# Fewer filler matmuls ahead of the first transposes and ahead of the first query product

### Which function is being tuned?

```python
def block(x, ...):                       # L0, and again as L3
    shortcut = x
    y = _ln(x, ln1_g, ln1_b)             # the first norm
    y = pad_to_28x28(y)                  # four windows of 14 x 14
    qkv = windows(y) @ qkv_w + qkv_b     # the query product is the first third
    q, k, v = heads(qkv)                 # 12 heads of 16
    attn = q * 16 ** -0.5 @ k.T + rel_h(q) + rel_w(q)
    out = softmax(attn) @ v
    x = shortcut + (out @ proj_w + proj_b)
    y2 = _ln(x, ln2_g, ln2_b)
    return x + gelu(y2 @ mlp_w1 + mlp_b1) @ mlp_w2 + mlp_b2

x = block(x, L0)
x = x + bottleneck(layernorm(x))         # L1
x = x + softshrink_mixer(rfft2(x))       # L2
x = block(x, L3)
```

### Which lines change?

The opening fillers are eleven in place of sixteen. Between the transposes of the first norm and the query product of the first block stand two in place of three; the same place of the last block (L3) keeps its three.

```diff
@@ front_pe
             def front_pe(pe):
                 for t in range(TILES):
                     N1.transposes_pe(pe, t)
-                keep_warm(3, REL_BANKS[1])
+                keep_warm(2 if first else 3, REL_BANKS[1])
                 N1.wait_saved(pe)
                 pe.wait_ge(qkv_loaded, 16 * len(qkv_loads))
@@ the program of TensorE
                 pe.wait_ge(idle_set, 1)
-                keep_warm(16, 5)
+                keep_warm(11, 5)
                 pe.wait_ge(start_loaded, 16)
```

### Where does the old version spend its time?

How to read it: one execution, slowest core, us unless ns; L and a number is a source line. 1 busy time by engine, 2 the same in 40 slices (tenths; PEclk the granted TensorE clock), 3 DMA queues, 4 the chain that set the end, 5 groups by cost and what they waited for, 6 DMA issues and landing times.

```text
span 135.5 us, 3426 instructions; the slowest of 8 cores (134.1 to 135.5 us)
## 1 busy us (share of the span) xinstructions
PE 128.3 (95%) x1344; PEld 105.8 (78%) x1344; DVE 73.1 (54%) x239; ACT 78.3 (58%) x235; POOL 23.4 (17%) x52
## 2 busy tenths in 40 slices
PE   6999999999999979998999999999989999998992
PEld 6987977576868869996778897888766767787991
DVE  6511867997877570044301471558898797473002
ACT  4557088599669337261526018639689696816420
POOL 8026400100000059307200003600010000003000
PEclk9999999999999999999999999999999999999999
DMA  4659940000007860398100000000000000000001
GB/s 93 144 91 105 219 126 9 5 0 0 5 0 139 209 189 15 63 192 230 37 0 5 0 0 0 5 0 5 0 7 0 0 5 0 5 0 0 5 0 58
DMA packets 5544, 6.66 MB, mean 49 GB/s; under 512 B 552, under 2 KB 4264, under 8 KB 5528
## 3 DMA queue, kind: packets, MB, share of 16 engines
q1 hardware_dynamic: 5384, 6.34, 21.9%
q10 hardware_dynamic: 144, 0.10, 0.3%
HBM read 6.24 MB, written 0.20 MB: 47 GB/s over the span
## 4 chain that ended last, share of the span: by engine, by line
PE 82%; DVE 14%; issue 1%; POOL 1%; POOLq 0%
PE ps L167 12%; PE ps L542 10%; PE ps L516 10%; PE ps L655 8%; PE ps L434 6%; PE ps L483 6%; PE ps L648 5%; PE ps L562 4%; PE ps L595 3%; DVE neg_max L772 2%; PE ps L527 2%; DVE probs L778 2%; DVE q_img L731 2%; DVE x_n L224 2%; PE ps L450 2%; PE ps L460 2%
## 5 line engine op out<-in xcount | busy, mean ns | idle before, releaser
L853 ACT ACTIVATE probs<-ps,neg_max 112x196 f32<-112x196 f32 (+1 forms) x62 | 26.2, 438 | 9.1 <-DVE neg_max L772 8.8
L167 PE MATMUL ps<-idle_operand 128*128 128x128 f32 x166 | 24.2, 301 | 1.1 <-DVE idle_operand L1157 1.1
L167 PEld LDWEIGHTS ps<-idle_operand 128*128 128x128 f32 x166 | 22.7, 215 | 1.7 <-DVE idle_operand L1157 1.1
L772 DVE TENSOR_REDUCE neg_max<-ps 112x2 f32<-112x392 f32 (+2 forms) x32 | 17.4, 549 | 5.1 <-PE ps L516 2.9
L516 PE MATMUL ps<-L_k_win,q_img 124*112 124x196 f32 x96 | 19.8, 335 | 0.4 <-issue 0.4
L542 PE MATMUL ps<-constants_and_vectors,probs 112*98 112x112 f32 (+1 forms) x124 | 18.1, 270 | 1.1 <-DVE probs L778 1.1
L542 PEld LDWEIGHTS ps<-constants_and_vectors,probs 112*98 112x98 f32 (+1 forms) x124 | 11.8, 127 | 7.3 <-DVE probs L778 4.7
L778 DVE TENSOR_SCALAR probs<-probs,inv 112x196 f32<-112x196 f32 (+1 forms) x62 | 17.0, 316 | 0.1
L516 PEld LDWEIGHTS ps<-L_k_win,q_img 124*112 124x112 f32 x96 | 14.8, 176 | 2.4 <-issue 2.4
L853 ACT ACTIVATION_READ_ACCUMULATOR probs<-ps,neg_max 112x1 f32 (+1 forms) x62 | 13.3, 215 | 0.0
L359 ACT COPY probsT<-ps 98x448 f32<-98x448 f32 (+1 forms) x24 | 13.2, 556 | 0.2
(11 more groups left out here) (108 smaller groups left out, 185.9 us busy)
## 6 DMA issues: line engine op xcount, KB each, us to landing
L_w<-in_L_conv_mlp_w SPq DMA_DIRECT2D x4, 576.0 KB, 8.6
L_w_qkv<-in_L_conv_qkv_w SPq DMA_DIRECT2D x2, 432.0 KB, 6.6
L_w_proj<-in_L_proj SPq DMA_DIRECT2D x2, 288.0 KB, 6.5
vectors_along_channels<-in_along SPq DMA_DIRECT2D x1, 384.0 KB, 5.0
L_k_win<-in_key_onehot SPq DMA_DIRECT2D x4, 85.8 KB
L_rel_pos<-in_L_rel_pos SPq DMA_DIRECT2D x12, 24.5 KB, 2.2
dft<-in_dft SPq DMA_DIRECT2D x1, 288.0 KB, 5.8
idft<-in_idft SPq DMA_DIRECT2D x1, 288.0 KB, 6.6
```

What stands on the lines that cost most here:

```text
L167: nc.tensor.matmul(ps[:, bank, 0:128], idle[:, :], idle[:, :], start=True, stop=True)
L772: nc.vector.tensor_reduce(neg_max[0:q, s % RING, 0:n], S[s % 3][0:q, 0:n, :], AXX, ALU.max, negate=True).then_inc(max_done, 1)
L853: ex = nc.scalar.activation(probs[0:q, s % RING, t, :], S[s % 3][0:q, t, :], ACT.Exp, bias=neg_max[0:q, s % RING, t:t + 1], accum_out=sums ...
```

### How fast was the old version?

| what | value |
|---|---|
| time, median of 3 runs | 137.24 us (137.16 to 137.34) |
| the profiled execution's own time | 137.28 us |
| its span, slowest core (core 0) | 135.5 us |
| spans of cores 0 to 3 | 135.5, 134.9, 135.4, 135.3 us |
| spans of cores 4 to 7 | 134.2, 134.5, 134.5, 134.1 us |
| TensorE busy, share of the span | 128.3 us, 95% |
| fillers on the chain that ended last | 12% of the span |
| core 0: second tile of the normalised tokens written | 4.94 to 5.32 us |
| core 0: ScalarE's wait for the constants ends | 5.31 us |
| core 0: transposes of the first norm, first start | 7.55 us |
| core 0: save by ScalarE | 8.19 us, lasts 0.56 us |
| core 0: save by VectorE | 8.27 us, lasts 0.54 us |
| core 0: query weights (432 KB) | issued at 1.66 us, 5.0 us to landing |

### What happened to the run time?

Change in run time: -0.78%.

| changed kernel | time, us (median) | kernel before beside it, us | ratio, 95% interval |
|---|---|---|---|
| first measurement | 136.14 | 137.29 | 0.9922 [0.9908, 0.9936] |
| second measurement | 136.50 | 137.24 | 0.9940 [0.9919, 0.9961] |
| third measurement | 136.07 | 137.32 | 0.9914 [0.9900, 0.9927] |

The changed kernel is 0.6 to 0.9% faster. The first trace of it came from a disturbed execution of 309.39 us, so the trace of the third measurement (an execution of 136.09 us) is read here.

The account below looks back on a forecast made before the run. The prediction took TensorE as the bound almost throughout, held at the start only by its own fillers. Query product 1.5 us earlier, 0.1 us allowed for transfers, written as 137.24 - 1.35 = 135.9 us; range 135.3 to 136.9.

Parts of the forecast that it names:

- The fillers, not inputs, held TensorE: Opening on core 0: sixteen fillers hold TensorE for 6.66 us; constants land at 5.31 us, normalised tokens are written at 5.32.
- The gain reaches the end: Whole span: core 4's query product starts 1.26 us before core 0's, and its span is 134.2 us against 135.5.
- Where the query product would start: First block on a slow core: query product at about 7.4 us, 1.5 us earlier than 8.91 us.
- The spacing of the passes: Opening fillers at the slow clock: one pass costs 0.21 us, though it lasts 421 ns.
- The 22 passes: Eleven opening fillers, two passes each: end at about 1.05 + 4.7 = 5.75 us, behind the inputs.
- the time of the transposes: First norm, before the clock rises: 0.44 us times 421/275 is 0.67 us, so they end at 6.45 us.
- The rest up to the query product: Behind the transposes: saves end at about 7.15 us, two fillers at 7.3, query weights come at 6.7 to 7.1.
- The last sum: Whole kernel: 0.1 us allowed for transfers behind the gain, then 137.24 - 1.35 = 135.9 us.
- Cores with an early clock: Core 4: normalised tokens set a new limit, gain only about 0.7 us, to 133.5 us, below core 0 at 134.1.
- Which cores are slow: Across cores: core 0 taken as one of the slow ones, span 135.5 us, against core 4 with 134.2 us.
- The clock stays low: Rival, query, key and relative products: 421/275 of their durations over 5 us more, costs 1.7 us, about 137.6 us; slower 0.09.

### Why was the prediction right, and where a term was off?

The forecast was 135.9 us with a range of 135.3 to 136.9 and faster as the likely side; measured were 136.14, 136.50 and 136.07 us against 137.2 to 137.3 us.

**Main cause.** The kernel became faster because TensorE reaches the transposes of the first norm earlier, and with them the query product. On the slowest core the query product started at 7.73 us in place of 8.91, and the span fell by the same 1.2 us, to 134.3 us. With eleven opening fillers alone, and three behind the transposes as before, the ratio was 0.9942 [0.9924, 0.9960], beside 0.9940 for both parts in the same comparison. With the one filler behind the transposes taken away alone it was 1.0006 [0.9996, 1.0015]. So the opening carries the gain, and the second edit brought nothing that these runs can see.

**The fillers, not inputs, held TensorE: right.** On the slowest core of the kernel before, the normalised tokens were written at 5.32 us and the transposes started at 7.55 us. On the slowest core of the changed kernel they start at 5.91 us, right behind the last filler.

**The gain reaches the end: right.** The span of a core is the start of its query product plus 126.5 to 126.6 us: 8.91 and 135.5, 7.65 and 134.2 before; 7.73 and 134.3, 7.00 and 133.6 after. The exceptions are cores whose value bias lands late.

**Where the query product would start: mis-sized.** The forecast had it at 7.4 us on a core with a late clock; it was 7.73 us. The spacing of the passes was right: at the low clock they start 0.21 us apart. Two terms were too small. The 22 passes were forecast to be over at 5.75 us, and the transposes started at 5.91 us, since the very first pass holds the next one for 0.38 us and not for 0.21. And the time of the transposes was scaled by 421/275, the ratio of the durations of single passes. Passes overlap, so a run of them goes by the spacing of their starts, 0.21 us at the low clock and 0.11 us at the high one: from their first start to their last end the transposes took 1.06 us in place of 0.60, and were over at 6.97 us in place of the forecast 6.45. The rest up to the query product took 0.75 us in place of the forecast 0.95, because the two fillers behind the transposes came at the rise of the clock and were over (7.41 us) before VectorE's save (7.63 us). The two small terms were short by 0.52 us together; that 0.2 us of it cancelled against the third was luck, and 0.33 us was left.

**The last sum.** 1.5 us less the 0.1 us allowed for transfers is 1.4 us, and the forecast took off 1.35, which makes 0.05 us. The forecast for the slowest span was 134.1 us; it was 134.3 us.

**Cores with an early clock: gain too large, and wrong in the limit.** The forecast had core 4's gain cut to 0.7 us, to 133.5 us, by the normalised tokens. Cores 4 to 7, the early ones before, took 134.1 to 134.5 us; the five fastest after (cores 0, 2, 4, 5 and 6) took 133.6 to 134.0 us, 0.5 us less, and core 4 itself 134.0 us. What held several of them was the query weights: on core 4 of the changed kernel the save of VectorE was done at 6.58 us and the weights came at 7.31 us, so that the query product started at 7.44 us.

**Which cores are slow: not the same ones each time.** The forecast reckoned core 0 as one of the slow cores and core 4 as an early one. With sixteen opening fillers, cores 0, 2 and 3 had the late clock in one traced execution and cores 1, 5 and 7 in another. The slowest span was steady (135.5 and 135.6 us) while the core that had it changed. This did not alter the sum, since the metric is the slowest of eight, but it means that a gain must be read between late cores or between early ones and not by the number of a core.

**The clock stays low: did not happen with eleven, did with six.** The way to the other side was that the shorter opening leaves the clock low for the first products, which would then take 421/275 of their time over some 5 us more, for 1.7 us. With eleven the twelve passes of the query product and the first key product took 2.80 us on every core, as before. With six opening fillers in place of eleven the kernel took 142.15 us against 137.24 for the kernel before. TensorE was then idle for 1.0 to 1.5 us ahead of the transposes. On one slow core it was idle from 3.98 to 5.44 us, the same twelve passes took 5.41 us, the clock stayed low until about 20.5 us, and the scores started 6.4 us late. So the danger was real, and its price was almost four times the forecast one, by both of its terms: the low clock costs 5.41/2.80 = 1.93 times the time and not 1.53, and it lasted for some 13 us and not 5. It did not strike every core: two cores of that execution, with the same work of TensorE up to the query product (fillers to 3.98 us, transposes from 4.98 us), had spans of 134.3 and 139.6 us. What told them apart is not in what TensorE had done until then. The Trainium skill, in "TensorE: Matmul & The Clock Gate", section "What's actually happening", says that the chip watches TensorE's activity by a period which runs free and does not start with the kernel. The traces fit that, though they do not show it: with sixteen opening fillers TensorE was busy without a break from 1.05 us on all eight cores, and the first short pass came between 3.99 and 6.76 us, so that the same fillers ended anywhere between 6.37 and 7.71 us.

**What is left.** One of the three measurements of the changed kernel was 0.4 us above the other two. In its traced execution the slowest core was held by the value bias, which landed at 16.04 us. Issuing that load about 1.1 us earlier changed nothing beside executions in which no span was above 134.3 us (136.10 against 136.07 us). One execution of 136.86 us had no span above 134.3 us either, so part of the spread lies outside the spans. The second and the third measurement were taken on different chips, on which the kernel before took 137.24 and 137.32 us. What causes the 0.4 us is open.

### What carries over to other kernels?

Fillers that keep TensorE busy past the moment at which the first real operand is there delay what follows: here the five fillers taken away were worth 1.59 us, of which 0.42 us went back to transposes at the low clock. But taking too many leaves an idle stretch ahead of the first products, and the kernel can pay for the low clock several times what it saved (against sixteen, six fillers cost 4.9 us and eleven gained 0.7 to 1.2 us; no number in between was run, so where it turns is open). With several cores, look at the core whose clock rises last, since it sets the time. Cost the real work that moves ahead of the rise by the spacing of the passes at the low clock, and not by the ratio of their durations.

### What did the runs show of the hardware?

- The granted clock column read 1.00 over the first microseconds of every kernel, while passes took 421 ns, against 275 ns later; only a fall after a rise showed in it (0.50 on core 1 with six opening fillers, with passes of 631 ns). The level has to be read from durations there.
- A pass of a filler lasted 421 ns at the low clock and 275 ns at the high one (a ratio of 1.53), but passes started 0.21 us and 0.11 us apart. The twelve passes of the query and first key product took 5.41 us and 2.80 us (1.93).
- An idle stretch of 1.1 us (6.52 to 7.62 us, core 1 with six opening fillers), right after the clock had risen and behind another of 1.3 us (3.99 to 5.25 us), ended with a granted clock of 0.50. With eleven opening fillers an idle stretch of 1.07 us at the same place (6.37 to 7.44 us, core 4) left the passes at 379 ns, and with three fillers behind the transposes so did one of 1.52 us (6.62 to 8.14 us, core 5).
- With six opening fillers two cores with the same work of TensorE and the same idle stretch of 0.99 us up to the query product differed: short passes from 8.6 us on one, and passes of 634 ns still at 16.0 us on the other.
- The landing of one and the same load varied: the query weights, issued at 1.65 us, landed after 4.6 to 6.4 us, and the value bias, issued at 8.36 us, after 4.4 to 7.7 us.
